# A batch's three steps without output projection: the quarter's products and VectorE's events two key groups earlier

## The chip, the core and the metric

The kernel runs on one core of one Trainium2 chip. TensorE (PE) does the matrix products into PSUM, VectorE (DVE) and ScalarE (ACT) work on what comes out, GpSimd (POOL) adds probability tiles and issues scattered stores, and SyncE (SP) issues the other transfers. Each engine has its own program in order, and semaphores tie the five together. The metric is the device time of one execution, in microseconds; less is better.

## The reference, cut to what matters

One transformer layer over 8 sequences of 1024 tokens with 512 features, in float32, with a mixture of 32 experts behind it:

```python
h = tok(x)                                   # 8 x 1024 x 512
h = h + attn(layernorm(h))                   # 16 heads of 32; S = K Q^T * scale, masked, minus distance; softmax
h = h + ffn(layernorm(h))

def ffn(h):
    scores = sqrt(softplus(h @ gate_w.T))    # router over 32 experts, bias added for the choice
    topk_idx = top_k(scores + bias, 6)       # weights: chosen scores over their sum, times 1.5
    pos = cumsum(one_hot(expert)) - 1        # place in the expert's list; past 192 it is dropped
    routed = sum over chosen experts of w_down(silu(w_gate x) * (w_up x)) * weight
    shared = clip(silu(h @ sg.T) * (h @ su.T), -10, 10) @ sd.T
    return routed + shared
```

## The kernel before

There are three stages: embed, attend, experts. The change is in attend, which holds most of the time. It runs 32 **steps**, one for each batch and each group `g` of four heads (g = 0 to 3). A step goes through 12 **key groups** `m`. Groups 0 to 3 are the first half of the queries, with 512, 384, 256 and 128 queries, groups 4 to 11 the second half, with 512 queries in groups 4 to 8 and then 384, 256 and 128. Groups 3 and 11 are the narrow ones.

TensorE's program in one group is: the scores of the group (`scores`, L1598, L1602 and where the diagonal lies L1608), a gap A, the product of the probabilities of the group before with the values (`attend_group`, L1621), a gap B, the scores of one row tile of the step after this one (`row_scores`, L1574), a gap C. The row tile's maxima are taken by VectorE (`row_maxima`, L1234, four instructions a group), since they go into the next step's exponent. TensorE's second pair of scores in a group waits until VectorE is through with two of the four row tiles of the group before, and the next row scores wait for all four, because all of these share a ring of six PSUM banks.

All other products, the **dense** ones, are put into the gaps by a table and pass through one single PSUM bank, `ps_dense`: each waits until the one before it was read out (`use.free`). The dense work of a step is the projections for a later step (`q`, `k`, `v`), the sums of probabilities, the turned maxima, and, from the second batch on, one **quarter** of the tokens of the batch before, 256 rows: two `turn` (transposes of the normalised rows), `route` (router), two `up` (shared expert), `place` (counts, for the places in the experts' lists), two `down`. In a step with g = 0 there are eight output projections on top. In steps 1 to 3 there are none.

VectorE's part of a quarter consists of **events**, each put by a table behind the dense gaps A and B of a group and ahead of the row maxima (a pair `(m, 0)`) or behind the row maxima (`(m, 1)`): statistics, normalise, `soft_sum`, `invert_gate` (L1395, one for each half of the inner dimension), `gate` (L1402, L1404, L1406), `choose` (the six experts, L1306 to L1319), `count_chosen` (L1324, L1328). `find_places` (L1335 to L1357) and `add_shared` (L1410) have no table of their own, they stand where `place` and `down` stand. `find_places` reads `place` out of the dense bank with its first instruction.

ScalarE takes the exponents (L1064) and reads most dense products out. POOL adds the probabilities of each wide group onto the first of its half (`add_probs`, L979) when the exponents of the group are through, multiplies heads (L986), and issues the scattered stores of the quarter before (L990), one or two a group.

The two lines that set the order of one group on VectorE's side:

```python
take_dense(st, m, A, chain); take_dense(st, m, B, chain); tail_events(st, m, 0, norm, chain)
row_maxima(st.s + 1, m); add_narrow / invert_sums; tail_events(st, m, 1, norm, chain); take_dense(st, m, C, chain)
```

Of the kernel before, what the change touches and what calls it, by code (L numbers as in the profile page):

```python
# [140 lines left out]
def embed(nc, io, dram, common):  # L141
    with ExitStack() as ctx:  # L142
# [316 lines left out]
        def _(pe):  # L459
# [37 lines left out]
            for b in range(NB + 1):  # L497
# [30 lines left out]
A, B, C = range(3)  # L528
# [4 lines left out]
OUT_AT = ((0, A), (0, C), (1, C), (2, B), (6, B), (7, A), (8, A), (9, A))  # L533
QUARTER = (("turn", 0), ("turn", 1), ("route", 0), ("up", 0), ("up", 1), ("place", 0), ("down", 0), ("down", 1))
QUARTER_AT = {True: ((4, A), (4, C), (5, C), (6, C), (8, C), (11, A), (11, B), (11, C)),
              False: ((4, A), (4, C), (5, C), (6, C), (8, C), (11, B), (11, B), (11, C))}
STATS_AT = {True: (2, 1), False: (0, 1)}
NORMALISE_AT = {True: (3, 1), False: (1, 1)}
SOFT_SUM_AT = {True: (7, 1), False: (6, 1)}
CHOOSE_AT = {True: (8, 1), False: (8, 1)}  # L540
COUNT_AT = {True: (10, 0), False: (10, 0)}
INVERT_GATE_AT = ((7, 1), (9, 1))
GATE_AT = {True: ((7, 1), (10, 1)), False: ((7, 1), (10, 1))}
RSTD_AT = {True: 3, False: 1}
SOFT_PLUS_AT = {True: 6, False: 6}
ROOT_AT = {True: 7, False: 8}
LATE_SUMS_AT, LATE_MAXIMA_AT, EARLY_SUMS_AT, EARLY_MAXIMA_AT = (1, A), (2, A), (5, A), (5, B)
PIECES = 4
LATE_INVERT, EARLY_INVERT = (1, 1, 4, 4), (6, 8, 8, 9)
# [96 lines left out]
def attend(nc, io, dram, common):  # L646
    with ExitStack() as ctx:
# [178 lines left out]
        def dense(n):  # L826
            return Use(ps_dense, dense_full, dense_free, n)
# [204 lines left out]
        def _(act):  # L1032
# [57 lines left out]
            def guess_rstd(x, k=here):  # L1090

                act.wait_ge(var_done, x + 1)
                nc.scalar.activation(k.rstd, k.variance, ACT.Ln).then_inc(rstd_log, 1)
                act.wait_ge(rstd_log, x + 1)
                nc.scalar.activation(k.rstd, k.rstd, ACT.Exp, scale=-0.5).then_inc(rstd_guessed, 1)
# [20 lines left out]
            def soft_plus(x, k=here):  # L1116

                act.wait_ge(abs_done, x + 1)
                nc.scalar.activation(k.size, k.size, ACT.Exp, scale=-1.0).then_inc(soft_e_done, 1)
                act.wait_ge(soft_e_done, x + 1)  # L1120
                nc.scalar.activation(k.soft_w, k.size, ACT.Identity, bias=1.0).then_inc(soft_w_done, 1)
                nc.scalar.activation(k.soft_ln, k.size, ACT.Ln, bias=1.0).then_inc(soft_ln_done, 1)

            def guess_root(x, k=here):
                act.wait_ge(soft_done, x + 1)
                nc.scalar.activation(k.score, k.soft, ACT.Ln).then_inc(root_log, 1)
                act.wait_ge(root_log, x + 1)
                nc.scalar.activation(k.score, k.score, ACT.Exp, scale=0.5).then_inc(root_guessed, 1)
# [19 lines left out]
            def step(st):  # L1148
                for m in range(N_GROUPS):
# [9 lines left out]
                    if st.t is not None:  # L1159
                        x, first = QUARTERS * st.t + st.g, st.g == 0  # L1160
                        if m == RSTD_AT[first]:
                            guess_rstd(x)
                        if m == SOFT_PLUS_AT[first]:
                            soft_plus(x)
                        if m == ROOT_AT[first]:
                            guess_root(x)
# [39 lines left out]
        def _(dve):  # L1206
# [54 lines left out]
            def take_stats(k, tiles, chain):  # L1261
                dve.wait_ge(tail_consts_in, 16 * len(tail_consts))
                for j in range(k.n):
                    chain.done(nc.vector.bn_stats(k.stats[:, j, :], tiles[j]))
                take_moments(k, chain)
# [126 lines left out]
            def invert_gate(x, m, inner_t):  # L1392

                dve.wait_ge(gate_e_done, MC * x + m + 1)
                nc.vector.reciprocal(inner_t[:, m, :], inner_t[:, m, :]).then_inc(gate_inverted, 1)  # L1395
# [26 lines left out]
            def tail_events(st, m, after, norm, chain):  # L1422
                x, first = QUARTERS * st.t + st.g, st.g == 0
                if (m, after) == STATS_AT[first]:
                    for j in range(2):
                        dve.wait_ge(hidden_in[j], 16 * (x + 1))
                    take_stats(here, [tile[:] for tile in hidden], norm)
                if (m, after) == NORMALISE_AT[first]:
                    dve.wait_ge(rows_free, x + 1)
                    normalise(x, here, [rows[st.g % 2][:, j, 0:D] for j in range(2)], [tile[:] for tile in hidden], norm)  # L1430
                if (m, after) == SOFT_SUM_AT[first]:
                    soft_sum(x, here, dense(st.number("route", 0)), chain)
                if (m, after) == INVERT_GATE_AT[0]:
                    invert_gate(x, 0, inner_t)
                if (m, after) == GATE_AT[first][0]:
                    gate(x, 0, inner_t, gate_up[0], dense(st.number("up", 0)), chain)
                if (m, after) == CHOOSE_AT[first]:
                    choose(x, here, chain)
                if (m, after) == COUNT_AT[first]:
                    count_chosen(here, chain)  # L1440
                if (m, after) == INVERT_GATE_AT[1]:
                    invert_gate(x, 1, inner_t)
                if (m, after) == GATE_AT[first][1]:
                    gate(x, 1, inner_t, gate_up[1], dense(st.number("up", 1)), chain)
# [616 lines left out]
```

## Time and profile before

| what | value |
|---|---|
| median of 3 runs | 3522.24 us (3519.59 to 3523.66) |
| profiled execution, first to last instruction | 3573.7 us (its own time; nothing else is recorded around it) |
| PE busy | 3211.0 us, 90% |
| DVE busy | 2111.2 us, 59% |
| POOL busy | 1669.2 us, 47% |
| ACT busy | 1218.6 us, 34% |
| steps with a quarter | 28, of which 21 have g = 1, 2 or 3 |

Busy shares are averages over the three stages. The attention steps with a quarter lie between about 620 and 3120 us of the span, and a step takes some 82 to 92 us.

### The profile page before, as it was taken

How to read it: one execution, taken by the hardware profiler on the slowest of the kernel's cores; microseconds unless marked ns; L12 is line 12 of the kernel's file. 1: busy time of each engine (PE TensorE's matmuls, PEld its weight loads, DVE VectorE, ACT ScalarE, POOL GpSimd, SP SyncE). 2: the span in 40 equal slices, each digit the busy share in tenths (PEclk: the TensorE clock that was granted, in tenths of full speed). 3: DMA queues.
4: the chain of work that ended last, by engine and by line, in shares of the span. 5: the costliest groups of instructions: out<-in, count | busy, mean ns of one | idle time of the engine just before them, and what ended most of it. 6: DMA issues, size and time to landing. Idle time of an engine off the chain costs nothing. (4 is left out here: it accounts for less than half of the span.)

```text
span 3573.7 us, 61644 instructions
## 1 busy us (share of the span) xinstructions
PE 3211.0 (90%) x20366; PEld 1661.6 (46%) x20366; DVE 2111.2 (59%) x5862; ACT 1218.6 (34%) x2823; POOL 1669.2 (47%) x924
## 2 busy tenths in 40 slices
PE   4567999999999999999999999999999998787997
PEld 2333434444444444444444444444444444355775
DVE  6853344466646664666466646664666467655655
ACT  3661333333333332333233323333333233311111
POOL 5740345355435553555355535553555356543332
PEclk8878999999999999999999999999999998878999
DMA  5872300112121101010101010101010100206996
GB/s 178 307 267 63 108 31 1 45 48 79 52 75 34 37 14 57 16 37 13 55 19 37 13 55 19 37 13 55 19 37 13 54 19 13 77 1 184 258 256 146
DMA packets 123825, 253.64 MB, mean 71 GB/s; under 512 B 38844, under 2 KB 41532, under 8 KB 121072
## 3 DMA queue, kind: packets, MB, share of 16 engines
q1 hardware_dynamic: 79168, 200.36, 16.8%
q0 software_dynamic: 44048, 49.26, 5.4%
q8 instruction: 169, 2.77, 0.3%
q14 instruction: 152, 1.25, 0.1%
q10 hardware_dynamic: 288, 0.00, 0.0%
HBM read 144.61 MB, written 202.16 MB: 97 GB/s over the span
## 5 line engine op out<-in xcount | busy, mean ns | idle before, releaser
L979 POOL TENSOR_TENSOR a_first_probs<-a_first_probs,a_probs 128x2048 f32<-128x2048 f32 (+2 forms) x256 | 950.3, 3712 | 936.8 <-ACT a_probs L1064 845.1
L1234 DVE CUSTOM_DVE_ANT_0 a_unused<-a_ps_ring,a_work 128x512 bf16<-128x512 f32 (+3 forms) x1536 | 779.1, 555 | 818.1 <-PE a_ps_ring L1574 814.0
L1064 ACT ACTIVATE a_probs<-a_ps_ring 128x512 f32<-128x512 f32 (+3 forms) x1280 | 508.4, 473 | 373.5 <-PE a_ps_ring L1608 266.8
L1598 PE MATMUL a_ps_ring<-a_k_t,a_q_t 32*128 32x512 f32 (+3 forms) x3072 | 434.1, 535 | 87.3 <-DVE a_row_max L1234 64.3
L1574 PE MATMUL a_ps_ring<-a_q_t,a_k_t 32*128 32x512 f32 (+3 forms) x3072 | 389.1, 545 | 14.5 <-DVE a_row_max L1234 12.5
L990 POOL DMA_INDIRECT d_slots<-a_rows,a_place_i x349 | 347.1, 994 | 78.8 <-issue 70.7
L986 POOL TENSOR_TENSOR a_attn_t<-a_attn_t,a_sum_inv 128x512 f32<-128x512 f32 x64 | 81.9, 1280 | 483.6 <-DVE a_sum_inv L1249 483.5
L1598 PEld LDWEIGHTS a_ps_ring<-a_k_t,a_q_t 32*128 32x128 f32 x3072 | 153.8, 184 | 288.2 <-issue 128.3
L1574 PEld LDWEIGHTS a_ps_ring<-a_q_t,a_k_t 32*128 32x128 f32 x3072 | 144.0, 188 | 281.8 <-issue 255.4
L1621 PE MATMUL a_ps_heads<-a_probs,a_values 128*32 128x512 f32 (+3 forms) x2560 | 265.6, 488 | 0.0
L1562 PE MATMUL a_ps_dense<-a_work,a_q_w 128*128 128x512 f32 x512 | 242.0, 616 | 16.4 <-PEq L142 7.5
L1558 PEld LDWEIGHTS a_ps_dense<-a_v_w,a_work 128*128 128x128 f32 x2048 | 234.4, 192 | 37.1 <-issue 36.2
L1562 PE MATMUL a_ps_dense<-a_work,a_k_w 128*128 128x512 f32 x512 | 237.8, 607 | 12.0 <-ACT a_rows_t L1099 9.1
L1558 PE MATMUL a_ps_dense<-a_v_w,a_work 128*128 128x128 f32 x2048 | 246.5, 279 | 1.6 <-ACT a_k_t L1044 0.9
L1064 ACT ACTIVATE a_first_probs<-a_ps_ring 128x512 f32<-128x512 f32 x256 | 135.8, 606 | 322.5 <-PE a_ps_ring L1608 299.5
L1249 DVE RECIPROCAL a_sum_inv<-a_sum_inv 128x128 f32<-128x128 f32 x256 | 229.7, 928 | 1.8 <-ACT a_sum_inv L1083 1.8
L1641 PE MATMUL a_ps_dense<-a_o_w,a_attn_t 128*128 128x512 f32 x448 | 209.7, 611 | 5.2 <-issue 4.0
L1973 POOL DMA_INDIRECT out<-x_y,x_index x64 | 90.5, 1414 | 232.4 <-DMA out<-x_y,x_index 115.7
L1673 PE MATMUL a_ps_dense<-a_sd,a_inner_t 128*128 128x512 f32 x224 | 151.6, 813 | 47.5 <-DVE a_gate_up L1335 42.4
L1602 PE MATMUL a_ps_ring<-a_row_shift,a_key_shift 5*128 5x512 bf16 (+3 forms) x1536 | 166.1, 328 | 0.0
L1562 PEld LDWEIGHTS a_ps_dense<-a_work,a_q_w 128*128 128x128 f32 x512 | 94.1, 194 | 145.4 <-issue 116.4
L1562 PEld LDWEIGHTS a_ps_dense<-a_work,a_k_w 128*128 128x128 f32 x512 | 92.4, 190 | 135.3 <-issue 116.5
(284 smaller groups left out, 4364.4 us busy)
## 6 DMA issues: line engine op xcount, KB each, us to landing
d_hidden<-e_hidden SPq DMA_DIRECT2D x7, 2048.0 KB, 8.2
d_normed_t<-e_normed_t SPq DMA_DIRECT2D x7, 2048.0 KB, 12.2
a_work<-d_normed_t SPq DMA_DIRECT2D x7, 2048.0 KB
a_hidden<-d_hidden SPq DMA_DIRECT2D x56, 256.0 KB, 2.8
out<-a_hidden SPq DMA_DIRECT2D x56, 256.0 KB
d_slots<-a_rows SPq DMA_DIRECT2D x32, 408.8 KB, 5.9
x_rows<-d_slots SPq DMA_DIRECT2D x32, 408.8 KB
x_w_gate<-w_gate SPq DMA_DIRECT2D x16, 512.0 KB
```

The costliest lines, as they stand in the source:

```text
L979: nc.gpsimd.tensor_tensor(total_of, total_of, probs_of(m)[:, :, 0:width], ALU.add).then_inc(added, 1)
L990: nc.gpsimd.indirect_dma_start(slot_rows, bass.IndirectOffsetOnAxis(ap=place_i[:, j, choice:choice + 1], axis=0), rows[:, j, :], None, bou ...
L1064: nc.scalar.activation(probs_of(m)[:, h, 0:width], score_bank(m, h)[:, 0:width], ACT.Exp).then_inc(exp_done, 1)
L1234: nc.vector.tensor_tensor_reduce(unused[:, (HG * k + h) % N_UNUSED, 0:width], row_bank(k, h)[:, 0:width], decay[:, at:at + width], 1.0, NE ...
L1249: nc.vector.reciprocal(sum_inv[half][:, cols], sum_inv[half][:, cols]).then_inc(sums_inverted, 1)
L1558: mm = nc.tensor.matmul(use.bank[:, t * P:(t + 1) * P], normed_t[:, c, tile * P:(tile + 1) * P], w[:, c, g * P:(g + 1) * P], start=(c == 0 ...
L1562: mm = nc.tensor.matmul(use.bank[:], w[:, c, g * P:(g + 1) * P], normed_t[:, c, half_cols(half)], start=(c == 0), stop=(c == DC - 1))
L1574: nc.tensor.matmul(row_bank(k, h)[:, 0:width], k_t[g][dims, i * P:(i + 1) * P], q_t[g][dims, j0:j0 + width], start=True, stop=True).then_i ...
L1598: nc.tensor.matmul(score_bank(m, h)[:, 0:width], q_t[st.g][dims, j * P:(j + 1) * P], k_t[st.g][dims, i0:i0 + width], start=True, stop=False)
L1602: mm = nc.tensor.matmul(score_bank(m, h)[:, 0:width], key_shift[dims, j * P:(j + 1) * P], row_shift[st.g % 2][dims, i0:i0 + width], start= ...
L1621: mm = nc.tensor.matmul(ps_heads[dims, at], values[g][:, j, dims], probs_of(m)[:, h, 0:width], start=(j == 0), stop=(j == last_j))
L1641: mm = nc.tensor.matmul(use.bank[:], attn_t[:, g, i * P:(i + 1) * P], o_w[:, g, :], start=(g == 0), stop=(g == G - 1))
```

## The change

Only tables change, and only for steps with g = 1, 2, 3 (the key `False`; `True` is g = 0). `INVERT_GATE_AT` becomes a table with both keys.

```diff
 QUARTER = (("turn", 0), ("turn", 1), ("route", 0), ("up", 0), ("up", 1), ("place", 0), ("down", 0), ("down", 1))
 QUARTER_AT = {True: ((4, A), (4, C), (5, C), (6, C), (8, C), (11, A), (11, B), (11, C)),
-              False: ((4, A), (4, C), (5, C), (6, C), (8, C), (11, B), (11, B), (11, C))}
+              False: ((2, B), (3, A), (4, A), (4, C), (6, C), (9, A), (10, A), (10, C))}
...
-SOFT_SUM_AT = {True: (7, 1), False: (6, 1)}
-CHOOSE_AT = {True: (8, 1), False: (8, 1)}
-COUNT_AT = {True: (10, 0), False: (10, 0)}
-INVERT_GATE_AT = ((7, 1), (9, 1))
-GATE_AT = {True: ((7, 1), (10, 1)), False: ((7, 1), (10, 1))}
+SOFT_SUM_AT = {True: (7, 1), False: (4, 1)}
+CHOOSE_AT = {True: (8, 1), False: (6, 0)}
+COUNT_AT = {True: (10, 0), False: (7, 1)}
+INVERT_GATE_AT = {True: ((7, 1), (9, 1)), False: ((5, 0), (7, 0))}
+GATE_AT = {True: ((7, 1), (10, 1)), False: ((5, 1), (8, 1))}
 RSTD_AT = {True: 3, False: 1}
-SOFT_PLUS_AT = {True: 6, False: 6}
-ROOT_AT = {True: 7, False: 8}
+SOFT_PLUS_AT = {True: 6, False: 4}
+ROOT_AT = {True: 7, False: 5}
```

The instructions are the same in kind and number; POOL's and SP's programs are the same row for row. Three places show how the order moves (instructions that only set registers are left out of the rows).

VectorE in a step with g = 1, between the row maxima of group 5 and those of group 6. Before, the four row maxima of group 6 follow those of group 5 at once, and a reciprocal of the probability sums and `soft_sum` (L1292) stand behind them:

```order
L1234 ISA a_unused,a_row_max<-a_ps_ring,a_work 128x512
L1234 ISA a_row_max 128x1
L1248 REGISTER_ALU
L1249 RECIPROCAL a_sum_inv<-a_sum_inv 128x128
L1292 SCALAR_TENSOR_TENSOR a_soft<-a_soft_w,a_size 128x64
L1293 RECIPROCAL a_soft_w<-a_soft_w 128x64
```

With the change the first `gate` (L1402 to L1406) and the whole of `choose` (L1306 to L1319) stand between them, and the first row maximum of group 6 is the last row here:

```order
L1402 TENSOR_TENSOR a_inner_t<-a_gate_up,a_inner_t 128x256
L1404 TENSOR_TENSOR a_inner_t<-a_gate_up,a_inner_t 128x256
L1406 TENSOR_SCALAR a_inner_t<-a_inner_t 128x256
L1306 RECIPROCAL a_soft_w<-a_score 128x64
L1308 TENSOR_TENSOR a_soft_w<-a_soft_w,a_soft 128x64
L1310 TENSOR_TENSOR a_score<-a_soft_w,a_score 128x64
L1312 SCALAR_TENSOR_TENSOR a_soft<-a_score,a_router_b 128x64
L1316 MAX a_top<-a_soft 128x8 x2
L1319 MAX_INDEX a_late_top_at<-a_top,a_soft 128x8 x2
L1234 ISA a_unused,a_row_max<-a_ps_ring,a_work 128x512
```

So ten instructions now stand ahead of the row maxima of group 6 that stood behind those of groups 7 and 8.

VectorE in the same step, between the row maxima of group 8 and those of group 9 (L1234, 128x256). Before, `choose` comes there, behind the two reciprocals of the sums:

```order
L1249 RECIPROCAL a_sum_inv<-a_sum_inv 128x128 x2
L1306 RECIPROCAL a_soft_w<-a_score 128x64
L1308 TENSOR_TENSOR a_soft_w<-a_soft_w,a_soft 128x64
L1319 MAX_INDEX a_late_top_at<-a_top,a_soft 128x8 x2
L1234 ISA a_unused,a_row_max<-a_ps_ring,a_work 128x256
```

Now the second `gate` comes there and directly behind it `find_places`, of which the first two rows and the last are shown:

```order
L1249 RECIPROCAL a_sum_inv<-a_sum_inv 128x128 x2
L1402 TENSOR_TENSOR a_inner_t<-a_gate_up,a_inner_t 128x256
L1404 TENSOR_TENSOR a_inner_t<-a_gate_up,a_inner_t 128x256
L1406 TENSOR_SCALAR a_inner_t<-a_inner_t 128x256
L1335 TENSOR_TENSOR a_gate_up<-a_is_top,a_ps_dense 128x384
L1337 TENSOR_TENSOR a_soft_ln<-a_chosen_b,a_score 128x64
L1357 CAST a_place_i<-a_place 128x12
L1234 ISA a_unused,a_row_max<-a_ps_ring,a_work 128x256
```

L1335 thus moved from group 11 to group 9, behind the three instructions of the second `gate`.

TensorE around `place` (L1681 to L1687) in the same step. Before, `place` stands in group 11 with the first `down` (L1673) directly behind it, then the row scores of group 11:

```order
L1681 MATMUL a_ps_dense<-a_chosen_b,a_before_b 128x64
L1684 MATMUL a_ps_dense<-a_counts_b,a_ones_b 128x32 x2
L1687 MATMUL a_ps_dense<-a_chosen_b,a_ones_b 128x32
L1673 MATMUL a_ps_dense<-a_sd,a_inner_t 128x512 x2
L1574 MATMUL a_ps_ring<-a_q_t,a_k_t 128x512 x2
```

Now it stands in group 9, and the next dense product behind it is the projection of the values (L1558), with the heads' product and the row scores of group 9 in between:

```order
L1681 MATMUL a_ps_dense<-a_chosen_b,a_before_b 128x64
L1684 MATMUL a_ps_dense<-a_counts_b,a_ones_b 128x32 x2
L1687 MATMUL a_ps_dense<-a_chosen_b,a_ones_b 128x32
L1621 MATMUL a_ps_heads<-a_probs,a_values 32x512 x4
L1574 MATMUL a_ps_ring<-a_q_t,a_k_t 128x256 x4
L1558 MATMUL a_ps_dense<-a_v_w,a_work 128x128 x16
```

The product that needs the dense bank behind `place` is another one, and it stands two instructions further back.

## Rows read from the trace of the kernel before

**Rows 1.** Waits of PE, 700 to 3116 us: total, times, longest in us.

```profile
PE a_ps_ring L1598 <- DVE a_row_max L1234: 50.9, 45, 5.1
PE a_ps_dense L1673 <- DVE a_gate_up L1335: 42.4, 25, 2.5
...
PE a_ps_dense L1562 <- ACT a_row_shift L1088: 7.5, 14, 0.6
```

**Rows 2.** PE's timeline, end of a g = 2 step: start, length, instruction, [idle before].

```profile
1609.67 0.38 PE L1598 MATMUL a_ps_ring<-a_k_t,a_q_t 32*128 32x128 f32 x2 [1.51 <-DVE a_row_max L1234]
...
1613.75 3.78 PE L1673 MATMUL a_ps_dense<-a_sd,a_inner_t 128*128 128x512 f32 x4 [2.44 <-DVE a_gate_up L1335]
1617.46 1.63 PE L1574 MATMUL a_ps_ring<-a_q_t,a_k_t 32*128 32x512 f32 x8
1619.02 1.98 PE L1673 MATMUL a_ps_dense<-a_sd,a_inner_t 128*128 128x512 f32 x4
```

**Rows 3.** PE's timeline, groups 5 to 8 of the same step.

```profile
1571.91 1.06 PE L1630 MATMUL a_ps_dense<-a_first_probs,a_ones 128*32 128x512 f32 x8
...
1574.10 1.14 PE L1574 MATMUL a_ps_ring<-a_q_t,a_k_t 32*128 32x512 f32 x8
...
1577.07 1.14 PE L1598 MATMUL a_ps_ring<-a_k_t,a_q_t 32*128 32x512 f32 x8
...
1579.35 1.36 PE L1574 MATMUL a_ps_ring<-a_q_t,a_k_t 32*128 32x512 f32 x8
1580.64 1.99 PE L1665 MATMUL a_ps_dense<-a_rows_t,a_sg 128*128 128x256 f32 x8
...
1584.29 1.14 PE L1598 MATMUL a_ps_ring<-a_k_t,a_q_t 32*128 32x512 f32 x8
...
1591.63 1.14 PE L1598 MATMUL a_ps_ring<-a_k_t,a_q_t 32*128 32x512 f32 x8
```

**Rows 4.** POOL's timeline, groups 5, 5 and 8 of the same step.

```profile
1574.79 4.54 POOL L979 TENSOR_TENSOR a_first_probs<-a_first_probs,a_probs 128x2048 f32<-128x2048 f32 x1
1579.48 1.00 POOL L990 DMA_INDIRECT d_slots<-a_rows,a_place_i  x1
...
1595.42 4.50 POOL L979 TENSOR_TENSOR a_first_probs<-a_first_probs,a_probs 128x2048 f32<-128x2048 f32 x1 [1.84 <-ACT a_probs L1064]
```

**Rows 5.** DVE's timeline, groups 5 to 9 of the same step.

```profile
1575.41 0.69 DVE L1234 CUSTOM_DVE_ANT_0 a_unused<-a_ps_ring,a_work 128x512 bf16<-128x512 f32 x1 [1.93 <-PE a_ps_ring L1574]
...
1583.98 1.30 DVE L1292 SCALAR_TENSOR_TENSOR a_soft<-a_soft_w,a_size 128x64 f32<-128x64 f32 x1
...
1590.34 1.75 DVE L1395 RECIPROCAL a_inner_t<-a_inner_t 128x256 f32<-128x256 f32 x1
...
1597.75 0.49 DVE L1306 RECIPROCAL a_soft_w<-a_score 128x64 f32<-128x64 f32 x1
1598.28 1.74 DVE L1308 TENSOR_TENSOR a_soft_w<-a_soft_w,a_soft 128x64 f32<-128x64 f32 x1
...
1601.63 0.42 DVE L1234 CUSTOM_DVE_ANT_0 a_unused<-a_ps_ring,a_work 128x256 bf16<-128x256 f32 x1
```

**Rows 6.** All engines' timeline, groups 8 and 9 of a last-batch step, without projections.

```profile
3020.73 0.59 DVE L1402 TENSOR_TENSOR a_inner_t<-a_gate_up,a_inner_t 128x256 f32<-128x256 f32 x1
...
3021.20 1.00 POOL L990 DMA_INDIRECT d_slots<-a_rows,a_place_i  x1 [0.16 <-POOL a_first_probs L979]
...
3021.82 5.08 DVE L1406 TENSOR_SCALAR a_inner_t<-a_inner_t 128x256 f32<-128x256 f32 x1
3022.20 4.54 POOL L979 TENSOR_TENSOR a_first_probs<-a_first_probs,a_probs 128x2048 f32<-128x2048 f32 x1
...
3027.37 0.59 PE L1598 MATMUL a_ps_ring<-a_k_t,a_q_t 32*128 32x384 f32 x2 [1.75 <-DVE a_row_max L1234]
```

**Rows 7.** Stretches: length, busy us of PE, PEld, DVE, ACT, POOL, granted clock, DMA.

```profile
2978.00:2982.00 4.00, 0.43 (x8) 0.10 (x4) 3.53 (x10) 0.41 (x2) 3.84 (x2) 0.80 0.00 0
...
2982.00:2987.00 5.00, 5.00 (x32) 2.39 (x34) 3.72 (x12) 1.81 (x5) 2.70 (x3) 0.50 0.02 2
```

More of the change, by code:

```diff
@@ L1432, in tail_events @@
                     soft_sum(x, here, dense(st.number("route", 0)), chain)
-                if (m, after) == INVERT_GATE_AT[0]:
+                if (m, after) == INVERT_GATE_AT[first][0]:
                     invert_gate(x, 0, inner_t)
@@ L1440, in tail_events @@
                     count_chosen(here, chain)
-                if (m, after) == INVERT_GATE_AT[1]:
+                if (m, after) == INVERT_GATE_AT[first][1]:
                     invert_gate(x, 1, inner_t)
```

## The prediction

> **What bounds the kernel now.** First I read who waits for whom on TensorE. Two waits lead, both on VectorE [rows 1]: the second pair of scores for row maxima (50.9 us in 45 waits), and the first `down` for `find_places` (42.4 us in 25 waits). TensorE is otherwise nearly gapless in these steps, so a step is as long as its products and these waits, and an edit counts by what it does to TensorE's waits. The timeline of a step's end shows both waits in group 11 [rows 2]: 1.51 us for row maxima, 2.44 us behind `place`, and then a `down` of 3.78 us where the next takes 1.98, and row scores of 1.63 us where others take 1.14 [rows 2, 3]. The slow part is a clock effect: after a long gap the granted clock stands at 0.50, the 1.2 GHz level, for 5.0 us [rows 7].
>
> Then I read VectorE beside POOL, since that decides the forecast. `choose`'s L1308 starts at 1598.28 and takes 1.74 us, until 1600.02; POOL's addition ran from 1595.42 to 1599.92 [rows 4, 5]. L1292 takes 1.30 us until 1585.28 in the same way. These instructions have two inputs in SBUF and stand still while POOL adds. Reciprocals and row maxima do not: L1306 takes 0.49 us in the middle of that addition. The last batch shows the worst form [rows 6]: L1402 ends after an addition, the clip L1406 starts at 3021.82, 0.62 us into POOL's store instruction (3021.20 to 3022.20), POOL's next addition starts straight behind, and the clip ends at 3026.90, after 5.08 us. TensorE then waits 1.75 us for row maxima, although an `up` covered most of it.
>
> **What goes away, per step.** In group 11: 1.5 + 2.4, the slow `down` 3.78 - 1.98 = 1.8, the slow row scores 1.63 - 1.14 = 0.5: 6.2 us [rows 2]. In group 4 a full `up` now stands between row scores and the next scores where a short `turn` stood, which spares about the same wait as group 5 will have (below), 1.0. In g = 2 a product no longer stands right behind a `turn`, 0.2 on average. Together 7.4 us; over 21 steps 155 us.
>
> **What moves early, groups 2 and 3.** The first `turn` comes right behind the turned maxima, whose bank ScalarE frees late: a projection already waits for that, 7.5 us in 14 waits, 0.5 each [rows 1]. The `turn` comes one row-score product (384 wide, so some three quarters of 1.14 us [rows 3]) sooner, so it waits some 1.4, and is then in front of the projection instead of hidden. I charge 0.75 net (0 to 1.4). The second `turn` and `route` find the bank free.
>
> **Groups 5 to 7, laid out.** Time zero is the start of scores(5), after `up` 0. With today's lengths the sums start at 1.3 and row scores(5) 2.2 later (1571.91 to 1574.10), at 3.5 [rows 3]. Row maxima can begin 1.31 behind that, at 4.8 (1575.41 behind 1574.10) [rows 3, 5]; VectorE comes from `soft_sum` and a reciprocal of 1.75 us at 4.6 to 5.2. At a good 0.6 us each, two are through at 6.1 to 6.5, all at 7.3 to 7.6. TensorE ends row scores(5) at 4.6 and, with no dense product left in that gap, wants the second pair at 5.1: a new wait of 1.3 (1.0 to 1.5).
>
> POOL's addition(5) starts 2.9 behind the sums (1571.91 to 1574.79), so 4.2 to 8.7 [rows 3, 4]. The first `gate` reaches L1402 at 7.4 and is held to 9.0; L1404 follows, the clip L1406 stands at 9.5, 0.6 us into POOL's store of 8.9 to 9.9. ScalarE is through with exponents(6) at about 9.1, so addition(6) runs 9.9 to 14.4 and the clip is held to 14.5, as in [rows 6]. `choose` then takes 2.3 (3.9 from 1597.75 to 1601.63, less 1.5 held) [rows 5], to 16.8 or a little later. Only now come row maxima(6), two of them at 18.1. TensorE has scores(6) to 7.1, row scores(6) at 8.1 (2.3 behind a clean start), `up` 1 from 9.2 for 3.65 (1580.64 to 1584.29), and wants the second pair of scores(7) at 13.3 [rows 3]. **New wait: 4.8 us.** Behind it comes the low clock: 1.8 + 0.5 after a gap of 2.4 [rows 2], half of 5.0 us, 2.5, after a longer one [rows 7]; with ends 1.4 and 2.5 I take 2.2, nearer the longer one.
>
> **Groups 8 to 10.** `count` is held by addition(7), but group 7's value projection hides it. Where L1306 stands at 1597.75 now, 6.1 behind scores(8) at 1591.63, the second `gate` will stand, and addition(8) runs there as today, 1595.42 to 1599.92 [rows 3 to 5]: L1402 is held to 1600.2, the clip stands at 1600.7, 0.6 into the next store. Addition(9) is ready, because `up` 1 (3.65) no longer stands between scores(8) and scores(9); it runs to about 1604.5, and the clip with it. L1335 ends at 1605.2. TensorE, which without that `up` is through `place`, the heads and row scores(9) some 6.9 behind scores(8), at 1598.5, can start the value projection at 1605.3. **New wait: 6.8 us**, and again 2.2 of low clock. The short row scores(8) with nothing behind them add 0.4. The `down`s of group 10 find everything done.
>
> **Group 11** has no dense product behind row scores now, so the next step's first scores wait about 1.1 in g = 1 and 2, while in g = 3 a gap at the loop's end covers it: 0.75 on average.
>
> **Transfers.** The hidden rows are stored and loaded one group sooner; they are not late today except in g = 2, where it costs TensorE little. POOL's and SP's programs stay. I charge nothing; if a load came late, VectorE's statistics would stand, which the first groups' row maxima feel.
>
> **Sum.** New: 0.75 + 1.3 + 4.8 + 2.2 + 0.4 + 6.8 + 2.2 + 0.75 = 19.2. Gone: 7.4. Net +11.8 a step. 19 steps have the projections that this layout uses: 224 us. The last batch's g = 2 and 3 have none and wait today already; I charge half, 12 us. Sum +236. Against the profiled execution's 3573.7 us that gives 3810; the median of the runs is 3522.24, 51 us less, and the change carried over gives 3758. I say **3750**. The likeliest case's own range, with low clock 1.4 to 2.5 twice, 1.0 to 1.5 in group 6, and 0 to 1.4 for the `turn`, is 3700 to 3800.
>
> **Rivals.**
>
> *The clip gets in ahead of the second addition.* In the one row I have it loses to an addition that started 0.38 us after it [rows 6]. If it won instead, the second `gate` would end at 1601.2 and TensorE's second wait be 3.4 less; in group 6 `choose` would meet addition(6) instead, 0.7 less. Net +7.7, 20 steps: 154, so **3676**. The Trainium skill, "SBUF — State Buffer", section "Who interferes with whom", says that whichever of the two engines issues first gets the shared ports for the whole instruction and the other blocks fully. By that rule the sum would be this rival's; the row, where the later addition won, speaks against it here.
>
> *Faster: the moved events miss POOL's additions.* The place is group 5 to 9, the price 4.8 + 2.2 falls to nothing, 6.8 + 2.2 to 1.4 (the second `gate` and L1335 alone still end 1.4 behind TensorE). New waits 0.75 + 1.3 + 0.4 + 1.4 + 0.75 = 4.6 against 7.4: -2.8 a step, 21 steps: -59, **3463**. It decides when VectorE is through with `gate` and `choose` between 8.7 and 9.9. For it: `gate` takes 1.5 and `choose` 2.3 unheld. Against it: POOL adds 4.5 of every 7 us in these groups, and the two events need 3.8.
>
> *Only one of the two long waits comes*, because the exponents come late enough to leave a gap: +11.8 less 7.0 or 9.0, 2.8 to 4.8 a step, **3580 to 3625**.
>
> *Even*: the waits only change place, **3522**.
>
> **How the numbers follow.** Both long waits 0.58, the clip ahead 0.14, one of two 0.12, faster 0.11, even 0.05. 3750 is the time of the first. From 3560 to 3810 the first three are held but for their edges, about 8 in 10. Within 0.2% (7 us) is about what a measurement of this kernel can tell from no change: faster 0.11, same 0.05, slower 0.84.
>
> **What the profile after would show.** The waits of scores for row maxima grow from 50.9 to over 120 us, with single ones of 4 to 5 us in group 7; a new wait of the value projection L1558 for L1335 appears, some 6 to 7 us 19 times; the wait of L1673 for L1335 falls to the g = 0 steps. L1406 has lengths near 5 us twice a step. The prediction is wrong if L1406 and L1308 stay short, if L1558 waits under 2 us, or if row maxima(6) are not late.

## The result and the profile after

The changed kernel takes 3781.19 us (median of 4 runs, 3777.65 to 3788.22), the kernel before 3522.95 beside it: ratio 1.0729, interval 1.0713 to 1.0746. Slower, as predicted; 3750 was said, with 3560 to 3810 as the range. The spans of the two profiled executions, 3573.7 and 3777.4 us, differ by 204 us and not 258, since the one of before lies 51 us above its median.

TensorE's waits in the changed kernel (waits of PE from 700 to 3350 us: total, times, longest), against [rows 1]:

```profile
PE a_ps_dense L1558 <- DVE a_gate_up L1335: 123.5, 19, 6.6
PE a_ps_ring L1598 <- DVE a_row_max L1234: 105.4, 78, 8.9
PE a_ps_ring L1598 <- ACT a_probs L1064: 15.6, 25, 2.2
...
PE a_ps_dense L1673 <- DVE a_gate_up L1335: 10.7, 8, 2.9
```

The first row is new: the value projection stands still 19 times, 6.5 us each, for `find_places`. The waits for row maxima have doubled, and the wait that the change was to remove is left in 8 steps, seven with g = 0 and the last one. The busy totals of the two pages say the rest: PE's busy time grows from 3211.0 to 3285.3 us for the same products (low clock, and scores that a wait splits), its idle time by 129 us, and DVE's busy time from 2111.2 to 2233.5 us for the same instructions. Which ones grew, the costliest groups show. VectorE's groups of the kernel before, 700 to 3116 us (busy us, mean ns | idle before):

```profile
L1308 DVE TENSOR_TENSOR a_soft_w<-a_soft_w,a_soft 128x64 f32<-128x64 f32 x28 | 37.5, 1338 | 1.0
L1406 DVE TENSOR_SCALAR a_inner_t<-a_inner_t 128x256 f32<-128x256 f32 x56 | 30.0, 537 | 1.9
L1402 DVE TENSOR_TENSOR a_inner_t<-a_gate_up,a_inner_t 128x256 f32<-128x256 f32 x56 | 28.7, 513 | 3.1
```

and of the changed kernel, 700 to 3350 us:

```profile
L1406 DVE TENSOR_SCALAR a_inner_t<-a_inner_t 128x256 f32<-128x256 f32 x55 | 99.0, 1800 | 1.9
L1402 DVE TENSOR_TENSOR a_inner_t<-a_gate_up,a_inner_t 128x256 f32<-128x256 f32 x55 | 92.4, 1679 | 0.7
L1308 DVE TENSOR_TENSOR a_soft_w<-a_soft_w,a_soft 128x64 f32<-128x64 f32 x28 | 86.1, 3074 | 1.0
```

The clip, the first product of the gate and the product in `choose` take 181 us more between them: they stand and do not compute. L1324 and L1292 are held less in their new places (49.9 us before and 18.0 after, 32.4 and 4.8), which makes up the difference to the 122 us. One step with g = 1 shows where. TensorE's timeline, groups 6 to 9:

```profile
1656.90 1.02 PE L1598 MATMUL a_ps_ring<-a_k_t,a_q_t 32*128 32x512 f32 x4
1658.61 0.70 PE L1598 MATMUL a_ps_ring<-a_k_t,a_q_t 32*128 32x512 f32 x2 [0.69 <-DVE a_row_max L1234]
...
1659.89 1.06 PE L1621 MATMUL a_ps_heads<-a_probs,a_values 128*32 128x512 f32 x8
...
1669.83 1.22 PE L1598 MATMUL a_ps_ring<-a_k_t,a_q_t 32*128 32x512 f32 x2 [3.06 <-DVE a_row_max L1234]
...
1693.44 5.26 PE L1558 MATMUL a_ps_dense<-a_v_w,a_work 128*128 128x128 f32 x32 [6.49 <-DVE a_gate_up L1335]
```

VectorE's timeline of the same step:

```profile
1661.92 0.49 DVE L1406 TENSOR_SCALAR a_inner_t<-a_inner_t 128x256 f32<-128x256 f32 x1
...
1662.90 4.04 DVE L1308 TENSOR_TENSOR a_soft_w<-a_soft_w,a_soft 128x64 f32<-128x64 f32 x1
...
1668.46 0.69 DVE L1234 CUSTOM_DVE_ANT_0 a_unused<-a_ps_ring,a_work 128x512 bf16<-128x512 f32 x1
...
1685.96 2.47 DVE L1402 TENSOR_TENSOR a_inner_t<-a_gate_up,a_inner_t 128x256 f32<-128x256 f32 x1
1688.47 0.43 DVE L1404 TENSOR_TENSOR a_inner_t<-a_gate_up,a_inner_t 128x256 f32<-128x256 f32 x1
1688.93 3.99 DVE L1406 TENSOR_SCALAR a_inner_t<-a_inner_t 128x256 f32<-128x256 f32 x1
1692.84 0.54 DVE L1335 TENSOR_TENSOR a_gate_up<-a_is_top,a_ps_dense 128x384 f32<-128x384 bf16 x1
```

and POOL's:

```profile
1661.30 1.00 POOL L990 DMA_INDIRECT d_slots<-a_rows,a_place_i  x1 [0.16 <-issue]
1662.32 4.53 POOL L979 TENSOR_TENSOR a_first_probs<-a_first_probs,a_probs 128x2048 f32<-128x2048 f32 x1
...
1683.64 4.52 POOL L979 TENSOR_TENSOR a_first_probs<-a_first_probs,a_probs 128x2048 f32<-128x2048 f32 x1 [3.43 <-ACT a_probs L1064]
1688.31 0.99 POOL L990 DMA_INDIRECT d_slots<-a_rows,a_place_i  x1 [0.15 <-issue]
1689.31 3.44 POOL L979 TENSOR_TENSOR a_first_probs<-a_first_probs,a_probs 128x1536 f32<-128x1536 f32 x1
```

The second gate goes as laid out: L1402 is held until addition(8) ends at 1688.16, the clip stands 0.62 us into the store, the next addition starts straight behind, and the clip ends with it at 1692.92. The first gate does not: its clip meets a store in the same way and is through in 0.49 us. L1308 of `choose`, one of the eleven instructions (not ten) that now stand ahead of row maxima(6), meets addition(6) instead, ends at 1666.94, and the first row maximum of group 6 starts at 1668.46. Behind each wait TensorE is slow (stretches: length, busy us of PE, PEld, DVE, ACT, POOL, granted clock, DMA):

```profile
1669.80:1674.20 4.40, 4.37 (x20) 0.93 (x20) 3.67 (x6) 2.06 (x4) 0.01 (x1) 0.50 0.02 6
...
1693.40:1698.60 5.20, 5.16 (x32) 5.07 (x32) 4.30 (x23) 0.00 (x0) 1.19 (x2) 0.71 0.02 3
```

At 0.50, the 1.2 GHz level, the heads' product takes 1.94 us where group 6 has 1.06.

### The profile page after: what moved, and what is told of

It reads as the page before. It is cut to its first block and busy times, and to the rows that moved or that the text cites. A ratio compares the mean times of both kernels' runs of the same rounds, so it can differ in the third digit from the quotient of the medians.

```text
span 3777.4 us, 61636 instructions
## 1 busy us (share of the span) xinstructions
PE 3285.3 (87%) x20358; PEld 1689.9 (45%) x20366; DVE 2233.5 (59%) x5862; ACT 1217.1 (32%) x2823; POOL 1669.8 (44%) x924
## 5 line engine op out<-in xcount | busy, mean ns | idle before, releaser
L1234 DVE CUSTOM_DVE_ANT_0 a_unused<-a_ps_ring,a_work 128x512 bf16<-128x512 f32 (+3 forms) x1536 | 778.8, 555 | 918.3 <-PE a_ps_ring L1574 915.2
L1598 PE MATMUL a_ps_ring<-a_k_t,a_q_t 32*128 32x512 f32 (+3 forms) x3072 | 488.3, 551 | 157.8 <-DVE a_row_max L1234 118.8
L1574 PE MATMUL a_ps_ring<-a_q_t,a_k_t 32*128 32x512 f32 (+3 forms) x3072 | 390.8, 566 | 14.5 <-DVE a_row_max L1234 12.5
L1558 PE MATMUL a_ps_dense<-a_v_w,a_work 128*128 128x128 f32 x2048 | 278.6, 301 | 125.0 <-DVE a_gate_up L1335 123.5
L1598 PEld LDWEIGHTS a_ps_ring<-a_k_t,a_q_t 32*128 32x128 f32 x3072 | 169.0, 189 | 406.3 <-DVE a_row_max L1234 197.8
L1558 PEld LDWEIGHTS a_ps_dense<-a_v_w,a_work 128*128 128x128 f32 x2048 | 266.4, 214 | 174.8 <-DVE a_gate_up L1335 131.1
L1621 PE MATMUL a_ps_heads<-a_probs,a_values 128*32 128x512 f32 (+3 forms) x2560 | 277.6, 507 | 0.0
L1574 PEld LDWEIGHTS a_ps_ring<-a_q_t,a_k_t 32*128 32x128 f32 x3072 | 133.4, 192 | 269.6 <-issue 243.7
L1602 PE MATMUL a_ps_ring<-a_row_shift,a_key_shift 5*128 5x512 bf16 (+3 forms) x1536 | 186.5, 341 | 0.0
L1069 ACT ACTIVATE a_values<-a_ps_dense 128x512 f32<-128x512 f32 x64 | 38.1, 595 | 450.2 <-PE a_ps_dense L1558 450.2
```

The source lines that it names most:

```text
L1234: nc.vector.tensor_tensor_reduce(unused[:, (HG * k + h) % N_UNUSED, 0:width], row_bank(k, h)[:, 0:width], decay[:, at:at + width], 1.0, NE ...
L1558: mm = nc.tensor.matmul(use.bank[:, t * P:(t + 1) * P], normed_t[:, c, tile * P:(tile + 1) * P], w[:, c, g * P:(g + 1) * P], start=(c == 0 ...
L1574: nc.tensor.matmul(row_bank(k, h)[:, 0:width], k_t[g][dims, i * P:(i + 1) * P], q_t[g][dims, j0:j0 + width], start=True, stop=True).then_i ...
L1598: nc.tensor.matmul(score_bank(m, h)[:, 0:width], q_t[st.g][dims, j * P:(j + 1) * P], k_t[st.g][dims, i0:i0 + width], start=True, stop=False)
L1602: mm = nc.tensor.matmul(score_bank(m, h)[:, 0:width], key_shift[dims, j * P:(j + 1) * P], row_shift[st.g % 2][dims, i0:i0 + width], start= ...
L1621: mm = nc.tensor.matmul(ps_heads[dims, at], values[g][:, j, dims], probs_of(m)[:, h, 0:width], start=(j == 0), stop=(j == last_j))
```

## The experiments

Ratios are against the kernel before, timed beside each run. The theory: POOL's additions hold VectorE's instructions with two SBUF inputs and the clip, and so make row maxima(6) and L1335 late. The rival: VectorE simply has too much ahead of them in the new order, held or not. A third question is why the first clip got through.

### Choose behind the row maxima

```diff
-CHOOSE_AT = {True: (8, 1), False: (6, 0)}
+CHOOSE_AT = {True: (8, 1), False: (6, 1)}
```

> The changed kernel with one entry altered: choose stands behind the row maxima of group 6 instead of ahead of them. Theory: L1308, held 4.0 us by POOL's addition, is all that makes row maxima(6) late, so the wait of about 3.0 us in group 7 goes, 20 times, and the low clock behind it (1.7 to 2.3 us): about 100 us, 3680. L1308 is still held, only nobody waits for it; the 6.5 us wait of the value projection stays. Rival: VectorE simply has that much work in groups 5 to 8 whatever the order, and the wait comes back for row maxima(7) in group 8: 3780.

Measured: 3663.2 us, ratio 1.0383 (1.0362 to 1.0405), 118 us less than the changed kernel. Its waits from 700 to 3120 us:

```profile
PE a_ps_dense L1558 <- DVE a_gate_up L1335: 123.5, 19, 6.6
PE a_ps_ring L1598 <- DVE a_row_max L1234: 34.9, 55, 1.1
```

In this stretch no wait for row maxima is over 1.1 us any more (one of 5.2 us stands behind it, in the last batch), and PE's busy time falls by 51 us (3285.3 to 3233.9). So the 3.0 us of waiting cost about as much again by the low clock behind them: 118 over 20 places is 5.9 each. The wait did not come back in group 8.

### Place behind the value projection

```diff
-False: ((2, B), (3, A), (4, A), (4, C), (6, C), (9, A), (10, A), (10, C))}
+False: ((2, B), (3, A), (4, A), (4, C), (6, C), (10, A), (10, C), (11, B))}
```

> The changed kernel with the last three entries of the quarter's table altered: place in gap A of group 10, the two downs in gap C of group 10 and gap B of group 11, so that the value projection of group 9 no longer waits for L1335. Theory: the 6.5 us wait and some 1.4 us of low clock go 19 times, but the second gate still ends late by the held clip, and row maxima(9) behind it make the second pair of scores(10) wait some 2.6 us, with a low clock behind it: net 3.4 us a step, about 3715. Rival: the bank and place itself are late, whatever reads them; then a wait of the same 6 to 7 us stands at the first down: 3780.

Measured: 3741.96 us, 1.0612 (1.0589 to 1.0634): 39 us less, 66 were expected. The waits of L1558 are gone, and those for row maxima grow from 105.4 to 154.6 us, 2.44 each in group 10, as expected. Of the 74 us of waiting that this leaves over, 34 were lost again in PE's busy time (3285.3 to 3319.3), as the low clock now fell on other products: behind one of these waits the granted clock is 0.51 over 3.0 us and 0.61 over the next 5.0. There was no wait of 6 us for the bank, so the rival fell.

### Three moves

```diff
-CHOOSE_AT = {True: (8, 1), False: (6, 0)}
+CHOOSE_AT = {True: (8, 1), False: (6, 1)}
-GATE_AT = {True: ((7, 1), (10, 1)), False: ((5, 1), (8, 1))}
+GATE_AT = {True: ((7, 1), (10, 1)), False: ((5, 1), (9, 1))}
-False: ((2, B), (3, A), (4, A), (4, C), (6, C), (9, A), (10, A), (10, C))}
+False: ((2, B), (3, A), (4, A), (4, C), (6, C), (10, A), (10, C), (11, C))}
```

> The changed kernel with choose behind the row maxima of group 6, the second gate behind those of group 9 instead of group 8, place in gap A of group 10 and the two downs in gaps C of groups 10 and 11; the other events and products stay early. Theory: both long waits go and nothing as long takes their place; left are about 0.7 in group 6, 0.5 in group 9 and 1.0 at the first down, against 7.4 us a step that the kernel before loses: about 3460 (3420 to 3510). Rival: moving the quarter early is itself the loss, since gaps in groups 5, 8 and 9 are uncovered then: 3560 or more.

Measured: 3628.68 us, 1.0276 (1.0248 to 1.0304). The expectation missed by 169 us. Its timeline, all engines, groups 9 and 10 of a step:

```profile
1626.62 3.83 DVE L1402 TENSOR_TENSOR a_inner_t<-a_gate_up,a_inner_t 128x256 f32<-128x256 f32 x1
1626.68 3.48 POOL L979 TENSOR_TENSOR a_first_probs<-a_first_probs,a_probs 128x1536 f32<-128x1536 f32 x1
...
1630.94 4.13 DVE L1406 TENSOR_SCALAR a_inner_t<-a_inner_t 128x256 f32<-128x256 f32 x1
...
1632.54 2.37 POOL L979 TENSOR_TENSOR a_first_probs<-a_first_probs,a_probs 128x1024 f32<-128x1024 f32 x1
...
1635.67 3.77 PE L1673 MATMUL a_ps_dense<-a_sd,a_inner_t 128*128 128x512 f32 x4 [4.88 <-DVE a_gate_up L1335]
```

The second gate now meets additions 9 and 10, waits through both (and through the multiplication of heads between them), and L1335 behind it makes the first `down` wait 4.88 us. The place of an event says little by itself; POOL's program beside it decides.

### The clip left out

```diff
-                nc.vector.tensor_scalar(inner, inner, LIMIT, -LIMIT, ALU.min, ALU.max).then_inc(inner_done, 1)
```

(the signal moves to L1404; lines behind it have numbers lower by two)

> The changed kernel with L1406, the clip to plus and minus 10 in the shared expert, left out in all steps; nothing else. Theory: the second gate then ends before addition(9) starts, L1335 comes 3.9 us sooner and the value projection waits 2.6 instead of 6.5 us; part of it is lost again, since L1337 behind it reads two SBUF operands and now meets addition(9) (over 3 us instead of 0.2), and row maxima(9) behind that make scores(10) wait some 1.5: about 3735 (3700 to 3750). Nothing changes in group 7. Rival: the value projection's wait is not due to the clip: 3775 to 3780.

Measured: 3723.6 us, 1.056 (1.0537 to 1.0582), 11 us under the expected value and inside its range. VectorE's timeline in group 9, and TensorE's:

```profile
1665.62 3.61 DVE L1337 TENSOR_TENSOR a_soft_ln<-a_chosen_b,a_score 128x64 f32<-128x64 bf16 x1
```

```profile
1665.76 5.47 PE L1556 MATMUL a_ps_dense<-a_v_w,a_work 128*128 128x128 f32 x32 [2.47 <-DVE a_gate_up L1335]
```

The projection waits 2.47 instead of 6.49 us, so the clip was 4.0 of it; and the next instruction with two SBUF inputs, L1337, takes the hold over (3.61 us), but with less behind it. The group-7 wait stayed at 3.06.

### Short additions, in the changed kernel and in the kernel before

```diff
-nc.gpsimd.tensor_tensor(total_of, total_of, probs_of(m)[:, :, 0:width], ALU.add).then_inc(added, 1)
+nc.gpsimd.tensor_tensor(total_of[:, 0:1, 0:P], total_of[:, 0:1, 0:P], probs_of(m)[:, 0:1, 0:P], ALU.add).then_inc(added, 1)
```

> The changed kernel, but POOL adds 128 of the 2048 (or fewer) columns of a key group's probabilities, all heads but the first left out, and 1 is added to the sums so that none is zero; the instruction's place and its waits stay. So the probability sums are not those of the reference. Theory: nothing holds L1402, L1406, L1308 then, both long waits and their low clock go; left are about 0.7 in group 6, 0.5 in group 9 and under 2 at the value projection: 3440 to 3500, and within 60 us of the kernel before with the same short additions. Rival (VectorE has too much ahead of row maxima(6) and of L1335 in this order, held or not): above 3650, and some 200 us above the kernel before with short additions.

> The kernel before with the same short additions, as the mark for the run above (the sums are not those of the reference here either). Theory: its waits in group 11 come from held instructions in part only, so it gains something too: 3430 to 3500. Rival: it does not change, 3510 to 3525.

Measured: changed 3496.31 us (0.9921, 0.9896 to 0.9945), before 3463.34 us (0.9824, 0.9791 to 0.9858). The difference of 258 us between the two kernels shrinks to 33. The groups of the changed kernel with short additions, 700 to 3100 us:

```profile
L1402 DVE TENSOR_TENSOR a_inner_t<-a_gate_up,a_inner_t 128x256 f32<-128x256 f32 x55 | 21.9, 398 | 0.7
L1406 DVE TENSOR_SCALAR a_inner_t<-a_inner_t 128x256 f32<-128x256 f32 x56 | 17.3, 308 | 1.9
L1308 DVE TENSOR_TENSOR a_soft_w<-a_soft_w,a_soft 128x64 f32<-128x64 f32 x28 | 6.3, 225 | 1.0
```

1800, 1679 and 3074 ns on average have become 308, 398 and 225. So 225 of the 258 us go with the length of the additions, and the order alone is worth about the 33 that remain. The short additions also end sooner for those that wait for them on ScalarE, which this pair does not separate; the run without the clip above shows the hold by itself for one instruction.

### The second gate in POOL's pause, and what stands behind it

```diff
+CHOOSE_AT = {True: (8, 1), False: (6, 1)}
+GATE_AT = {True: ((7, 1), (10, 1)), False: ((5, 1), (8, 0))}
+first run:   False: ((2, B), (3, A), (4, A), (4, C), (6, C), (10, A), (10, C), (11, C))}
+second run:  False: ((2, B), (3, A), (4, A), (4, C), (6, C), (11, A), (11, B), (11, C))}
```

> The changed kernel with choose behind the row maxima of group 6, the second gate ahead of the row maxima of group 8, where in the run of the three moves POOL has a pause of 1.7 us between its store and addition(8), place in gap A of group 10 and the downs in gaps C of groups 10 and 11. Theory: L1402 and L1406 of the second gate take 0.4 and 0.3 us there, L1335 is no longer late, the 4.9 us wait of the first down in the run of the three moves goes; find_places may still be held behind L1337 and cost scores(11) some 2: 3440 to 3500. Rival (the second gate is late wherever it stands): a wait of over 3 us for L1335 or row maxima stays in groups 8 to 11: above 3560.

> As the run with the gate in the pause, but place and the downs stand in group 11 (gaps A, B and C), nearly where the kernel before has them. Theory: with the second gate out of the way, L1335 is ready at once and the wait of 2.4 us for it is gone; find_places stands ahead of row maxima(11), and its instructions with two SBUF inputs can be held by addition(10), so the next step's first scores wait up to 2 us: 3450 to 3510. Rival: group 11 waits for L1335 as before: 3520 or more.

Measured: 3601.22 us (1.0222, 1.0189 to 1.0254) and 3552.33 us (1.0089, 1.0054 to 1.0124); both missed their ranges and came out in their rivals', though not for the rivals' reason. The gate itself did what was meant; the timeline of the second run:

```profile
1598.06 0.43 DVE L1402 TENSOR_TENSOR a_inner_t<-a_gate_up,a_inner_t 128x256 f32<-128x256 f32 x1
...
1599.89 4.53 POOL L979 TENSOR_TENSOR a_first_probs<-a_first_probs,a_probs 128x2048 f32<-128x2048 f32 x1 [1.71 <-ACT a_probs L1064]
```

It is through at 1599.27, before the addition. In the first run the hold only moved on, to one of the small instructions of `find_places` in group 10:

```profile
1615.77 3.87 DVE L1344 TENSOR_SCALAR a_over<-a_place 128x12 f32<-128x12 f32 x1
...
1621.76 0.40 PE L1598 MATMUL a_ps_ring<-a_k_t,a_q_t 32*128 32x128 f32 x2 [3.93 <-DVE a_row_max L1234]
```

Twelve columns wait as long as 256 do: the instruction ends at 1619.64, behind POOL's multiplication of heads (1616.02 to 1617.32) and the addition behind that, which ends at 1619.61. In the second run group 11 still waits 1.06 for row maxima, 0.16 for L1335 and 1.05 for the first `down` to be read out, and in three steps the early `turn` waits 3.4 us, since `normalise` (L1286, 2.99 us) meets an addition as well.

### The downs ahead of place

```diff
+first run:   False: ((3, A), (3, B), (4, A), (4, C), (6, C), (11, A), (10, C), (11, C))}
+second run:  False: ((2, B), (3, A), (4, A), (4, C), (6, C), (11, A), (8, C), (10, C))}
```

(choose and the gates as in the two runs above)

> The run with place last, with two more moves: the downs no longer stand behind place but in gap C of group 10 (where nothing covered the row scores) and gap C of group 11, since the second gate is through in group 8; and both turns go to group 3 (gaps A and B), since normalise is held by an addition at the start of some steps and the turn in group 2 then waits 3.4 us. Theory: the waits of 1.1, 0.2 and 1.05 us in groups 10 and 11 go (2.3 a step, 46 us) and those of the turns, 4 times some 5 us: 3552 less about 65, 3485 (3470 to 3510), under the kernel before. Rival: find_places ahead of row maxima(11) is held by addition(10) and the next step's first scores wait for it as long: 3535 to 3555.

> As the run with the downs ahead, but the first down in gap C of group 8 and the second in gap C of group 10, the turns left in groups 2 and 3. It covers the 0.5 us of group 9 and the 1.1 of group 11, and leaves the next step's first scores uncovered (0.7 or more, and what find_places delays row maxima(11)); the turn's waits at the start of some steps stay: theory 3515 (3495 to 3540). Rival, if the down in group 8 has to wait for the second gate and pushes additions 8 and 9 onto other instructions: above 3552.

Measured: 3491.07 us, ratio 0.9911 (0.9895 to 0.9928), and 3533.53 us, 1.0025 (1.0012 to 1.0038). The first is faster than both kernels, by 0.9% against the kernel before, and within 6 us of its expectation. The second is in its range: with one `down` in group 8, nothing covers the row scores of group 11, and in its trace the next step's first scores wait 1.6 us in g = 1 and 2. The waits of the first from 700 to 3120 us:

```profile
PE a_ps_ring L1598 <- DVE a_row_max L1234: 36.2, 45, 4.2
PE a_ps_ring L1598 <- ACT a_probs L1064: 18.9, 25, 3.5
PE a_ps_dense L1673 <- DVE a_gate_up L1335: 8.0, 8, 1.1
```

So moving `turn`, `route`, `up` and VectorE's events early was not the loss, as the rival of the three moves had it. It pays once the held instructions stand where POOL pauses or where nobody waits for what follows them, and once the `down`s cover the row scores; `place` and the second `down` stand in group 11 again here, so that these too can gain by moving early is not shown.

### The first clip delayed

In the changed kernel the 20 first clips that meet POOL's store start within 0.07 us of the end of the exponents that the next addition waits for, and win; the second clips start 2.2 us or more behind theirs, and lose. In the step shown (ScalarE's timeline):

```profile
1659.80 2.07 ACT L1064 ACTIVATE a_probs<-a_ps_ring 128x512 f32<-128x512 f32 x4 [2.42 <-PE a_ps_ring L1602]
...
1685.08 1.64 ACT L1064 ACTIVATE a_probs<-a_ps_ring 128x384 f32<-128x384 f32 x4 [1.61 <-PE a_ps_ring L1608]
```

the exponents end at 1661.87 and 1686.72, the clips start at 1661.92 and 1688.93.

```diff
+                    chain.done(nc.vector.reciprocal(pause.soft_w[:, 0, 0:16], pause.soft_w[:, 0, 0:16]))
                 nc.vector.tensor_scalar(inner, inner, LIMIT, -LIMIT, ALU.min, ALU.max).then_inc(inner_done, 1)
```

(in the first gate; the second run has 32 columns, `pause.soft_w[:, 0, :]`; in both runs `choose` waits for VectorE's chain before it starts; lines behind have numbers higher by two or three)

> The changed kernel with one small instruction more in the first gate: a reciprocal of 16 columns of a work tile that nobody reads then, between L1404 and the clip L1406, so that the clip starts 0.1 to 0.2 us later, still ahead of addition(6) by the trace. In the changed kernel that clip starts 0.00 to 0.07 us after the exponents that addition(6) waits for have ended, and it takes 0.49 us, while the second gate's clip starts over 2 us after its addition's exponents and takes 4.0. Theory: who is ready first has the ports; an addition whose exponents are through counts as first although POOL's store still runs. So the first clip now loses and takes 4.5 to 4.7 us in nearly all of the 20 places, choose ends 0.9 to 1.3 us later (L1308 is short then), the wait in group 7 grows from 3.0 to about 4.1: 3800 (3793 to 3815). Rival (the lengths follow from which half of the tile is clipped, or from addition(6) being of another width): the clip stays at 0.3 to 0.5 us, and the time within 5 us of 3781.

Measured: 3788.51 us (1.0749, 1.0729 to 1.0768), and the expectation missed: the clip starts 0.22 to 0.24 us behind the exponents in most steps and still takes 0.32 us, L1308 still 4.05:

```profile
1662.57 0.32 DVE L1408 TENSOR_SCALAR a_inner_t<-a_inner_t 128x256 f32<-128x256 f32 x1
...
1663.38 4.05 DVE L1308 TENSOR_TENSOR a_soft_w<-a_soft_w,a_soft 128x64 f32<-128x64 f32 x1
```

> As the run with the delayed clip, but the reciprocal in front of the clip has 32 columns instead of 16. There the first gate's clip started 0.22 to 0.24 us behind the end of the exponents that addition(6) waits for, 0.21 to 0.24 us ahead of addition(6), and still took 0.33 us. Two first gates of the kernel before, in the last batch, started 0.27 and 1.62 us behind the exponents of the next addition, with the same tile half and an addition of the same width, and took 5.1 us. Theory, sharpened: the order in which the two are ready decides, and the addition counts as ready some 0.25 us behind its exponents; with 32 columns the clip starts 0.30 to 0.36 behind them and still about 0.1 ahead of the addition, so it now takes 4.5 to 4.7 us in most of the 20 places, L1308 is short (0.2 to 0.8), choose ends 0.6 to 0.9 later than with 16 columns: 3803 (3796 to 3812). Rival: the clip is through as before (0.3 to 0.6 us), L1308 takes 4.0, and the time stays near 3790.

Measured: 3819.45 us (1.0828, 1.0805 to 1.0851), 7 us above the range. All 20 clips now lose:

```profile
1575.17 4.82 DVE L1408 TENSOR_SCALAR a_inner_t<-a_inner_t 128x256 f32<-128x256 f32 x1
...
1580.49 0.23 DVE L1308 TENSOR_TENSOR a_soft_w<-a_soft_w,a_soft 128x64 f32<-128x64 f32 x1
```

Their addition starts at 1575.30, 0.13 us after the clip did, and the exponents ahead of it end at 1574.85, 0.32 us before. A clip that starts 0.24 us behind the exponents wins, one at 0.32 loses, with the same instruction, tile half and addition. The last batch of the kernel before fits: there the exponents

```profile
3019.49 2.06 ACT L1064 ACTIVATE a_probs<-a_ps_ring 128x512 f32<-128x512 f32 x4 [3.06 <-PE a_ps_ring L1608]
```

end at 3021.55, 0.27 us ahead of the clip that takes 5.08 us in [rows 6].

## Why the prediction came out so, step by step

The sign, the place and the mechanism were right: two waits on VectorE, in groups 7 and 9, from instructions held by POOL's additions. Steps missed in both directions.

**Second gate, L1558: right.** The wait is 6.49 to 6.57 us, 19 times, against 6.8. The run without the clip shows that 4.0 of it is the clip's.

**Group 7: one step failed.** "The clip is held to 14.5, as in [rows 6]" did not happen. All 20 first clips that meet the store took about 0.49 us, so L1406 is long once a step and not twice; L1308 was held instead, and the wait is 3.0 and not 4.8 us. The rival with the clip ahead had this order for group 6, but not for group 9. The starts in the timeline do not decide this: by the two delayed runs a clip loses once the addition's exponents have ended some quarter of a microsecond earlier, although POOL's store is still running and the addition starts after the clip. The Trainium skill, "SBUF — State Buffer", section "Who interferes with whom", says that whichever of the two engines issues first gets the shared ports. I took [rows 6] as speaking against it, because POOL's addition starts after the clip there. If an addition counts as issued from about a quarter of a microsecond behind its exponents, both gates come out by that rule as they did; the issue itself is not to be seen in the traces.

For the sizes below I take the 18 steps with g = 1, 2, 3 that lie before the last batch, each from the start of its first scores to the next step's.

**Waits for row maxima**: 105.4 us, against "over 120"; 20 of 3.0, 35 of about 0.7, and one of 8.9 in the last batch, where no value projection stands in front. The wait in group 6 is 0.69 in the list, and 1.3 was charged, but it costs more than the list shows: from the start of its scores to the heads' product group 6 takes 3.01 us where the kernel before takes 1.29. So it costs 1.7, at a granted clock of 1.00. The eight products of L1598 stand there as four, two and two, with L1602 in between (1656.90 to 1659.89 above), and no longer in one row as in [rows 3]; the prediction put this at nothing. In front of the next step's first scores the list has 0.69 in g = 1 and 2, against 1.1; group 9 waits 0.49, against 0.4. The 0.75 for the early `turn` was too much: it waits 0.14 us a step for L1088, and the 7.5 us that a projection waited for it [rows 1] are gone.

**Low clock: about right in sum.** From the waiting pair of scores to the value projection takes 5.7 us on average, where the clean case in the run of the three moves takes 3.04: 2.7. The projection behind the second wait takes 5.4 against 3.77: 1.6. Together 4.3, and 4.4 were charged. In all, group 7 takes 9.86 us from its scores to the value projection, against 3.57 before: 6.3 more, where 4.8 + 2.2 = 7.0 were charged.

**What goes away: about right, with parts that miss.** I took one g = 2 step for all. The first `down` waited 35.4 us in the 18 steps, 2.0 a step and not 2.4 (three of these waits, 4.3 us, stand under "issue" and not in [rows 1]); its slow part was 2.2 and not 1.8, and the wait for row maxima in group 11 1.48, against 1.5. The 1.0 for group 4 stands in no list of waits, but scores(5) take 2.11 us to the sums before and 1.29 with the change: 0.8.

**Sum.** A step takes 83.45 us before and 94.32 with the change: 10.9 more, where 11.8 were predicted. TensorE's idle time is 7.2 of that and its busy time 3.6, where the prediction has 9.7 and 2.1 (14.8 of new waits less 5.1; 4.4 of low clock less 2.3). So waits were charged 2.5 us too much, in group 7 and at the `turn` above all, and busy time 1.5 too little, chiefly because scores that a wait splits were priced at nothing. That the two partly cancel is luck. The profile's own sum, 3810, lies 33 us above the profiled 3777, and 3750, carried over to the median, 31 us under 3781: the medians differ by 258 us, since the profiled execution of before is 51 us longer than its median. Where these 51 us lie, no trace here shows.

**The rival that ended faster** was priced at 3463, "the moved events miss POOL's additions". Its mechanism is real: with short additions the changed kernel takes 3496 us, and the run with the gate in the pause and the downs ahead 3491.

## What to carry to other kernels

Before an instruction with two SBUF inputs or a clip in SBUF is moved, lay POOL's program beside its new place, and ask not only whether an addition runs there but whether one is already released behind what runs: the instruction may start first and still wait for the whole of it. If it cannot be put into a pause, put it behind what TensorE waits for, so that the same hold delays nobody; of 258 us, 118 went with that one exchange. And price a wait between products that else run in one row by the time of the whole row, with and without it: a listed 0.69 us cost 1.7 here.

## What the runs showed of the hardware

- The point at which POOL's next addition counts as ahead of a waiting VectorE instruction lies between 0.24 and 0.27 us behind the end of ScalarE's exponents: 20 clips at about 0.23 took 0.32 us, one at 0.27 took 5.08, 20 at about 0.33 took 4.8. How POOL hands over inside is not to be seen in the trace.
- A short instruction is held as long as a long one: a TENSOR_SCALAR of 12 columns took 3.87 us, through two of POOL's instructions in a row.
- POOL's store is no pause from end to end: L1404, which starts 0.16 us into it, takes 0.42 us as it does without one, while the clip that starts 0.62 us into it takes 0.49 instead of 0.29 even where it wins.
- A longer wait did not cost more by the clock behind it: 2.7 us behind one of 3.0, where the granted clock was 0.50 over the next 4.4 us, and 1.6 behind one of 6.5, where it was 0.71 over the next 5.2.
- A wait of 0.69 us between two pairs of scores cost TensorE 1.7 us at a granted clock of 1.00.
